# One VectorE sum placed earlier, two small TensorE products placed later, and the first low halves of the weights behind a statistics step, in a one-core vision layer

## The chip, the cores and the metric

The kernel runs on one NeuronCore of a Trainium2 chip. The metric is the device time of one execution in microseconds (us), lower is better. A profiled execution has a span, from its first to its last instruction, and a time of its own, which is a little longer than the span.

## The reference, cut to what matters

Three levels of image patches in Hilbert order are projected, the two coarse levels are interpolated to 256 positions, and the three are joined and fused; a class token is put in front (257 rows of 192 for each of 8 images). Then comes a layer with a long convolution done by FFT, and a layer of 8 experts of which each row uses 2.

```python
outs = [_level(x, idx, W, b, p, GP) for idx, W, b, p in Ws]
outs = [outs[0]] + [_interp_linear(o, n_tokens) for o in outs[1:]]
h = concatenate(outs, axis=-1) @ Wf.T + bf
h = concatenate([broadcast_to(cls_tok, ...), h], axis=1)

# attention part: y = causal convolution of u = layernorm(h) with K
P = exp(dA[:, :, None] * ell[None, None, :])
K = einsum('dn,dnl->dl', CB, P).real
y = irfft(rfft(u, n=2*L, axis=1) * rfft(K, n=2*L, axis=1).T[None], n=2*L, axis=1)[:, :L, :]
h = h + y

# experts: top 2 of 8, gelu between two products
top_p, top_i = top_k(softmax(x @ w_gate), 2)
h = h + sum over the two of  top_p * (gelu(x @ w_fc[e]) @ w_proj[e])     # x = layernorm(h)
```

## The kernel before, in words

Every engine has its program written out by hand, one block each for SyncE (SP), GpSimd (POOL), ScalarE (ACT), VectorE (DVE) and TensorE (PE), and each runs strictly in the order in which it is written; the engines are held together by semaphores (`wait_ge`, `then_inc`). No scheduler is involved. So the order of the work around the change is the order of the lines.

**Stage 1, tokens and the convolution's table (about 0 to 63 us).** POOL gathers the pixels of the finest level with 32 indirect DMAs (L597), 16 for the first half of the positions and 16 for the second (`raw0_in[1]`). ACT turns them by image (`by_image`, L722), PE transposes them (`turn_level0`, L1407), ACT copies them into `tok` (`turned`, L729). The coarse levels and the fused weights meet in `zt`: its lower 64 partitions are copied by ACT (L716), its upper 64 are a sum by DVE (L1026, from PSUM and from `z_shared`, which L1022 copies). PE's `fused(half)` (L1421) multiplies `tok` by `zt` and gives `h`, in four pairs of images; ACT copies each to SBUF (L756) and after the first half writes the class token (L761). `fused(0)` waits for both halves of `zt` (`z_sb` at 2).
In the same time ACT and DVE build the convolution's table as a product of a y table (`ytab`) and an x table (`xtab`). `part_done(k)` on DVE (L974) multiplies a quarter of `xtab` by its sines, 128x1536 elements. PE's 48 products of the table (L1449, two passes each in float32) wait for all four quarters (`xtab_ready` at 4). DVE then picks the wanted columns into `kd` (L1042 to L1046), and PE's L1461 turns `kd`. `bounds(n)` (L1374) are products over pieces of the expert weights, which bound their size; they stand between the others.

**Stage 2, the transforms (about 70 to 127 us).** L1470 gives the spectrum of K (`khat`), L1472 and L1473 give two zero-frequency rows (`k0`), all of which ACT copies out (L748, L749). Then for the four pairs of images c, PE does `transform(c)` (two halves f, 16 passes of L1486), DVE multiplies by `khat` (`products(c, f)`, six operations L1132 to L1139), PE does `inverse(c)` (L1530), and DVE's `second_stats(c)` adds the result to `h` (L1146, `h2_ready`) and takes mean and variance (L1150 to L1154, then `root` asks POOL for the root). `transform(c)` for c over 0 waits for `prod_ready` of the pair before, `inverse(1)` waits for `h2_ready` at 2, thus for `second_stats(0)`.
`high_parts` (ACT, L801) and `low_parts` (DVE, L1093) split expert weights into two float16 parts, in units; the low half of a unit waits for its high half (`piece_high`), which waits for the DMA of the unit. SP issues the first units only after `h_sb` reaches 9, and further ones when `piece_low` says that a room is free.

**Stage 3, routing and 40 blocks of expert work (about 127 us to the end).** PE is the engine that works there almost without a gap.

PE's order around `fused(0)` and `fused(1)` is L1374, `fused(0)`, two `bounds`, L1449, `turn_level0(1)`, two `bounds`, L1461, `fused(1)`, L1470, L1472, L1473, `transform(0)`. The line numbers are those of the kernel before.

Of the kernel before, what the change touches and what calls it, by code (L numbers as in the profile page):

```python
# [31 lines left out]
ACT = mybir.ActivationFunctionType  # L32
AX = mybir.AxisListType

P = 128
B, CH, IMG = 8, 3, 64
D = 192
# [151 lines left out]
def vit_layer(nc, t, out):  # L189

    with ExitStack() as ctx:
# [3 lines left out]
        def sem(name):  # L195
            return ctx.enter_context(nc.semaphore(name))
# [197 lines left out]
        def x_tiles(c):  # L394

            if c == B // 2:
# [42 lines left out]
        kps_ready, ksb_ready, khat_ps, khat_ready = (sem("kps_ready"), sem("ksb_ready"), sem("khat_ps"),  # L439
                                                     sem("khat_ready"))  # L440
        zs_ps, zs_sb, last_ready, h_copied = sem("zs_ps"), sem("zs_sb"), sem("last_ready"), sem("h_copied")
        t2_ps, t2_sb, t1_ps, t1_sb = sem("t2_ps"), sem("t2_sb"), sem("t1_ps"), sem("t1_sb")
# [213 lines left out]
        def _(act):  # L656
# [88 lines left out]
            def khat_copies():  # L745

                act.wait_ge(khat_ps, 1)
                nc.scalar.activation(khat[:, :, :].rearrange("p (x y) d -> p x (y d)", x=2), ps[:, 4:6, 0:2 * D], ACT.Copy)  # L748
                nc.scalar.activation(k0[:, :, :].rearrange("p k d -> p (k d)"), ps[0:B, 6, 0:2 * D],  # L749
                                     ACT.Copy).then_inc(khat_ready, 1)  # L750
# [93 lines left out]

            first_norm(1)
            act.wait_ge(u00_ps, 1)
            nc.scalar.activation(k0u[:, 1], ps[0:B, 5, 0:D], ACT.Copy).then_inc(u00_ready, 1)
# [49 lines left out]
        def _(dve):  # L897
# [112 lines left out]
            def root(what):  # L1010
# [7 lines left out]

            part_done(0)
            part_done(1)  # L1020
            dve.wait_ge(zs_ps, 1)
# [5 lines left out]
                            ps[ROW0:P, 0:4, 0:2 * D].rearrange("p g (b d) -> p g b d", b=2),  # L1027
                            bc(bc(z_shared[ROW0:P, :], 1, 2), 1, 4), ALU.add).then_inc(z_sb, 1)
            part_done(2)
            part_done(3)  # L1030
# [45 lines left out]
            def first_norm_last():  # L1076

                dve.wait_ge(h_sb, 9)
                own.link(v.bn_stats(stats[0:B, 16], h_last[:, :]))
                own.link(v.bn_aggr(mv[0:B, 16], stats[0:B, 16]))  # L1080
                n = root("last")
                dve.wait_ge(u00_ready, 1)
                own.inc(v.tensor_tensor(k0u[:, 1], k0u[:, 1], k0[:, 1], ALU.mult))
                dve.wait_ge(rstd_ready, n + 1)
                own.link(norm(16, B, h_last[:, :], u_last[:, :]))
                own.inc(v.tensor_tensor(k0u[:, 0], u_last[:, :], k0[:, 0], ALU.mult))
# [102 lines left out]
            products(1, 0)  # L1189
            products(1, 1)  # L1190
            first_norm_last()
            low_parts(0, 1, 2)
            n0 = second_stats(0)
            products(2, 0)
# [152 lines left out]
        def _(pe):  # L1347
# [119 lines left out]
            for kt in range(KT):  # L1467
                dst = ps[:, 4 + kt // 2, (kt % 2) * D:(kt % 2) * D + D]
                for b in range(2):
                    mm(dst, lhsT=fwd_k[:, b, kt * P:(kt + 1) * P], rhs=kt_sb[:, :, b], start=b == 0, stop=b == 1)  # L1470

            mm(ps[0:B, 6, 0:D], lhsT=C["half0"], rhs=ytab[:, 0, :, 0], start=True, stop=True)  # L1472
            mm(ps[0:B, 6, D:2 * D], lhsT=C["ones"], rhs=sm[:, 13], start=True, stop=True).then_inc(khat_ps, 1)  # L1473

# [15 lines left out]
            pe.wait_ge(four_in, 16 * 4)  # L1490
            transform(0)
            pe.wait_ge(trace_ready, 1)
            mm(ps[:, 7, 2 * P:2 * P + 2], lhsT=C["ones"][:, 0:1].broadcast_to([P, P]), rhs=squares[:, :], start=True,
# [225 lines left out]
```

## Time and profile before

| what | value |
|---|---|
| median of three runs | 340.57 us (339.25 to 341.82) |
| the profiled execution, its own time | 338.73 us |
| its span | 336.9 us |
| mean granted TensorE clock | 0.916 of full speed |
| PE busy | 284.8 us, 85% of the span |
| DVE busy | 227.9 us, 68% |
| ACT busy | 176.0 us, 52% |
| POOL busy | 174.5 us, 52% |

Busy time of an engine says how long it worked, not what held the kernel up. The chain that ended last is the list of the pieces of work, each of which released the next; a microsecond saved on it, and only there, can be saved on the whole. In a timeline a row has a start, a duration, the engine and line, and in brackets the idle time ahead of it with what ended that idle time ("issue" where the profile shows no releaser).

### The profile page before, as it was taken

The numbers are of one execution on the slowest core, as the hardware profiler recorded it, in microseconds if no ns is written. First come the engines' busy times: TensorE is split into PE (matmuls) and PEld (weight loads), VectorE is DVE, ScalarE is ACT, GpSimd is POOL, SyncE is SP. The second block draws the span as 40 slices with busy tenths as digits, with TensorE's granted clock in tenths as the row PEclk, the third lists the DMA queues.
The fourth block names the chain that finished last, engine by engine and source line by source line (L and its number), as shares of the span: only waits on it lengthen the run. The fifth ranks groups of instructions, "written<-read, shape, count | busy, mean of one in ns | idle before, by whom it ended". The sixth has DMA issues, their size and how long they took to land.

```text
span 336.9 us, 7369 instructions
## 1 busy us (share of the span) xinstructions
PE 284.8 (85%) x2480; PEld 220.1 (65%) x2480; DVE 227.9 (68%) x518; ACT 176.0 (52%) x271; POOL 174.5 (52%) x149
## 2 busy tenths in 40 slices
PE   0295997999999998158799999999999999999960
PEld 0295756985555656048477788888877888887840
DVE  3899999657969976999799945544444554454430
ACT  4899973544242387820578744444444444444420
POOL 4777778321001335304347666666666667666431
PEclk9996569899999999656799999999999999999995
DMA  6968376500073312762995223232332223332200
GB/s 188 290 141 318 74 258 230 222 3 0 2 216 112 98 67 70 214 196 56 337 323 135 39 40 50 32 51 42 51 58 39 43 42 43 48 47 26 20 3 0
DMA packets 22960, 35.59 MB, mean 106 GB/s; under 512 B 5206, under 2 KB 16332, under 8 KB 22926
## 3 DMA queue, kind: packets, MB, share of 16 engines
q1 hardware_dynamic: 13262, 26.77, 25.1%
q0 software_dynamic: 8960, 7.25, 14.0%
q10 hardware_dynamic: 704, 1.10, 1.1%
q8 instruction: 23, 0.38, 0.5%
q14 instruction: 11, 0.09, 0.1%
HBM read 29.52 MB, written 7.16 MB: 109 GB/s over the span
## 4 chain that ended last, share of the span: by engine, by line
PE 68%; ACT 10%; DVE 10%; DMA 5%; issue 3%; SPq 1%; POOL 1%; POOLq 0%; DVEq 0%; ACTq 0%
PE ps L1617 20%; PE ps L1632 12%; PE ps L1640 8%; PE ps L1627 6%; PE ps L1530 5%; PE ps L1486 3%; ACT wroom L677 2%; ACT wroom L688 2%; PE ps L1421 2%; PE ps L1609 2%; DMA sroom<-a_imag 2%; DMA sroom<-x_rows,idx 2%; DMA stage<-w_proj 2%; PE ps L1374 1%; DVE wroom L1093 1%
## 5 line engine op out<-in xcount | busy, mean ns | idle before, releaser
L637 POOL DMA_INDIRECT out<-sroom,idx x40 | 64.2, 1606 | 53.2 <-DVE sroom L1316 33.7
L1617 PE MATMUL ps<-wroom,sroom 128*128 x400 | 73.2, 331 | 3.1 <-issue 2.4
L1323 DVE SCALAR_TENSOR_TENSOR sroom<-ps,wsc,sroom 128x768 f16<-128x768 f32 x40 | 40.7, 1017 | 37.6 <-ACT sroom L888 37.6
L888 ACT ACTIVATE sroom<-ps,wsc 128x768 f16<-128x768 f32 x40 | 36.0, 900 | 50.2 <-PE ps L1640 50.2
L628 POOL DMA_INDIRECT sroom<-x_rows,idx x40 | 45.4, 1134 | 29.8 <-DVE idx L1291 17.9
L884 ACT ACTIVATE sroom<-ps,wsc 128x768 f32<-128x768 f32 x40 | 36.0, 900 | 44.0 <-PE ps L1617 44.0
L1617 PEld LDWEIGHTS ps<-wroom,sroom 128*128 128x128 f16 x400 | 38.8, 99 | 26.9 <-issue 6.3
L1632 PE MATMUL ps<-wroom,sroom 128*128 x480 | 46.5, 247 | 0.2 <-DVE sroom L1323 0.2
L597 POOL DMA_INDIRECT sroom<-px,id_sb x32 | 37.5, 1170 | 9.8 <-issue 9.8
L1632 PEld LDWEIGHTS ps<-wroom,sroom 128*128 128x128 f16 x480 | 37.5, 98 | 3.1 <-issue 0.5
L604 POOL TENSOR_TENSOR rstd<-veps,mhalf 128x2 f32<-128x2 f32 (+3 forms) x11 | 9.6, 877 | 56.7 <-DVE veps L1014 56.7
L1316 DVE TENSOR_SCALAR sroom<-ps,gate 128x192 f32<-128x192 f32 x40 | 16.7, 418 | 31.0 <-PE ps L1632 29.3
L1640 PE MATMUL ps<-cst,sroom 128*128 128x128 f32 x240 | 32.7, 273 | 0.0
L1627 PE MATMUL ps<-wroom,sroom 128*128 x240 | 26.6, 246 | 1.1 <-ACT sroom L888 1.1
L1640 PEld LDWEIGHTS ps<-cst,sroom 128*128 128x128 f32 x240 | 26.4, 141 | 0.0
L1530 PE MATMUL ps<-sroom,inv_sb 128*128 128x384 f32 x64 | 21.7, 491 | 0.8 <-DVE hroom L1146 0.8
L1486 PE MATMUL ps<-uroom,fwd_sb 128*128 128x384 f32 x64 | 21.8, 491 | 0.1
L1363 PE MATMUL ps<-wroom,sroom 128*48 128x128 f32 x64 | 8.7, 302 | 15.0 <-DVE wroom L949 15.0
L1627 PEld LDWEIGHTS ps<-wroom,sroom 128*128 128x128 f16 x240 | 19.5, 98 | 1.6 <-issue 1.3
L1363 PEld LDWEIGHTS ps<-wroom,sroom 128*48 128x48 f32 x64 | 8.3, 137 | 15.2 <-issue 15.0
L1530 PEld LDWEIGHTS ps<-sroom,inv_sb 128*128 128x128 f32 x64 | 11.8, 190 | 9.3 <-issue 2.1
L1486 PEld LDWEIGHTS ps<-uroom,fwd_sb 128*128 128x128 f32 x64 | 11.9, 190 | 9.0 <-DVE wroom L1135 0.7
(275 smaller groups left out, 481.6 us busy)
## 6 DMA issues: line engine op xcount, KB each, us to landing
stage<-w_fc SPq DMA_DIRECT2D x5, 512.0 KB, 4.1
stage<-w_proj SPq DMA_DIRECT2D x5, 512.0 KB, 5.4
stage<-w_proj SPq DMA_DIRECT2D x4, 576.0 KB, 4.9
uroom<-w_fc SPq DMA_DIRECT2D x4, 512.0 KB, 6.9
uroom<-w_proj SPq DMA_DIRECT2D x4, 512.0 KB, 4.3
x_rows<-sroom SPq DMA_DIRECT2D x2, 800.0 KB
sroom<-w_fc SPq DMA_DIRECT2D x4, 384.0 KB, 4.8
sroom<-w_fc SPq DMA_DIRECT2D x8, 192.0 KB, 4.4
```

Of the source, the lines that this page charges most:

```text
L597: nc.gpsimd.indirect_dma_start(raw0[:, half, g * B * 3:(g + 1) * B * 3], None, t["px0"], bass.IndirectOffsetOnAxis(ap=id0[:, half * GP + g ...
L628: nc.gpsimd.indirect_dma_start(xs[:, r, :], None, x_rows, bass.IndirectOffsetOnAxis(ap=idx[:, i:i + 1].bitcast(U32), axis=0), bounds_check ...
L637: nc.gpsimd.indirect_dma_start(out_rows, bass.IndirectOffsetOnAxis(ap=idx[:, i:i + 1].bitcast(U32), axis=0), o_sb[:, i % O_RING, :], None, ...
L884: nc.scalar.activation(hs[:, par].rearrange("p (k n) -> p k n", k=2), ps[:, 0:2, 0:H // 2], ACT.Gelu_apprx_tanh, scale=fc_back).then_inc(h ...
L888: nc.scalar.activation(hh[:, par].rearrange("p (k n) -> p k n", k=2), ps[:, 2:4, 0:H // 2], ACT.Copy, scale=h_scale).then_inc(hh_ready, 1)
L1323: v.scalar_tensor_tensor(out=hl[:, par].rearrange("p (k n) -> p k n", k=2), in0=ps[:, 2:4, 0:H // 2], scalar=h_scale, in1=hh[:, par].rearr ...
L1486: ins = mm(ps[:, 2 * f + k, 0:2 * D], lhsT=fwd[:, m, kt * P:(kt + 1) * P], rhs=u[:, m, 2 * c:2 * c + 2, :], start=m == 0, stop=m == 1)
L1530: ins = mm(ps[:, y_bank(c) + lt, 0:2 * D], lhsT=inv[:, kt, lt * P:(lt + 1) * P], rhs=yhat[:, kt, 2 * c:2 * c + 2, :], start=kt == 0, stop= ...
L1617: ins = mm(ps[:, half, 0:H // 2], lhsT=x3[:, par, x * P:(x + 1) * P], rhs=fc16[:, bass.ds(e * H + (w * N_FC + half * (H // 2)), H // 2)], ...
L1627: mm(ps[:, 5 + par, 0:D], lhsT=hh[:, par, k * P:(k + 1) * P], rhs=pj16[:, bass.ds(e * HT * D + (N_PJ + k * D), D)], start=k == 0, stop=False)
L1632: ins = mm(ps[:, 5 + par, 0:D], lhsT=hidden[:, par, k * P:(k + 1) * P], rhs=pj16[:, bass.ds(e * HT * D + k * D, D)], start=False, stop=k = ...
L1640: ins = nc.tensor.transpose(ps[:, 2 + k // 3, (k % 3) * P:(k % 3 + 1) * P], hs[:, par, k * P:(k + 1) * P], ident)
```

## The change

Four edits, all of them of order. (1) On DVE the copy of `z_shared` and the sum into `zt` are written ahead of the first two x products (`part_done(0)` and `part_done(1)`), so that all four x products follow them. (2) On PE the two zero-frequency products go from ahead of `transform(0)` to behind it. They get a semaphore of their own (`k0_ps`, `k0_ready`); `khat_ps` is now given by the last product of the spectrum. (3) On ACT the copy of these two rows goes from `khat_copies` to behind `first_norm(1)`, and DVE waits for it ahead of the first product that reads it. (4) On DVE `second_stats(0)` is written ahead of `low_parts(0, 1, 2)`.

```diff
@@ ACT
                 act.wait_ge(khat_ps, 1)
-                nc.scalar.activation(khat[:, :, :].rearrange("p (x y) d -> p x (y d)", x=2), ps[:, 4:6, 0:2 * D], ACT.Copy)
-                nc.scalar.activation(k0[:, :, :].rearrange("p k d -> p (k d)"), ps[0:B, 6, 0:2 * D],
+                nc.scalar.activation(khat[:, :, :].rearrange("p (x y) d -> p x (y d)", x=2), ps[:, 4:6, 0:2 * D],
                                      ACT.Copy).then_inc(khat_ready, 1)
...
             first_norm(1)
+            act.wait_ge(k0_ps, 1)
+            nc.scalar.activation(k0[:, :, :].rearrange("p k d -> p (k d)"), ps[0:B, 6, 0:2 * D], ACT.Copy).then_inc(k0_ready, 1)
             act.wait_ge(u00_ps, 1)
@@ DVE
-            part_done(0)
-            part_done(1)
             dve.wait_ge(zs_ps, 1)
             v.tensor_copy(z_shared[ROW0:P, :], ps[ROW0:P, 6, 0:D]).then_inc(zs_sb, 1)
...
                             bc(bc(z_shared[ROW0:P, :], 1, 2), 1, 4), ALU.add).then_inc(z_sb, 1)
+            part_done(0)
+            part_done(1)
             part_done(2)
             part_done(3)
...
                 n = root("last")
+                dve.wait_ge(k0_ready, 1)
                 dve.wait_ge(u00_ready, 1)
...
             first_norm_last()
+            n0 = second_stats(0)
             low_parts(0, 1, 2)
-            n0 = second_stats(0)
             products(2, 0)
@@ PE
-                    mm(dst, lhsT=fwd_k[:, b, kt * P:(kt + 1) * P], rhs=kt_sb[:, :, b], start=b == 0, stop=b == 1)
-
-            mm(ps[0:B, 6, 0:D], lhsT=C["half0"], rhs=ytab[:, 0, :, 0], start=True, stop=True)
-            mm(ps[0:B, 6, D:2 * D], lhsT=C["ones"], rhs=sm[:, 13], start=True, stop=True).then_inc(khat_ps, 1)
+                    ins = mm(dst, lhsT=fwd_k[:, b, kt * P:(kt + 1) * P], rhs=kt_sb[:, :, b], start=b == 0, stop=b == 1)
+            ins.then_inc(khat_ps, 1)
...
             transform(0)
+            mm(ps[0:B, 6, 0:D], lhsT=C["half0"], rhs=ytab[:, 0, :, 0], start=True, stop=True)
+            mm(ps[0:B, 6, D:2 * D], lhsT=C["ones"], rhs=sm[:, 13], start=True, stop=True).then_inc(k0_ps, 1)
             pe.wait_ge(trace_ready, 1)
```

DVE's program at the end of stage 1, before (the first row is the last of the y table, the last are the statistics of `h`):

```order
L1001 TENSOR_TENSOR sroom<-sroom,wroom 128x192 [waits vec_own]
L974 TENSOR_TENSOR wroom<-wroom 128x1536 [waits xsin_ready,xenv_ready] x2
L1022 COPY sroom<-ps 64x192 [waits zs_ps]
L1026 TENSOR_TENSOR sroom<-ps,sroom 64x1536 [waits z_sb,z_ps,zs_sb]
L974 TENSOR_TENSOR wroom<-wroom 128x1536 [waits xsin_ready,xenv_ready] x2
```

And now; lines 974, 1034 and 1042 of before are 976, 1036 and 1044 of the changed kernel:

```order
L1003 TENSOR_TENSOR sroom<-sroom,wroom 128x192 [waits vec_own]
L1022 COPY sroom<-ps 64x192 [waits zs_ps]
L1026 TENSOR_TENSOR sroom<-ps,sroom 64x1536 [waits z_sb,z_ps,zs_sb]
L976 TENSOR_TENSOR wroom<-wroom 128x1536 [waits xsin_ready,xenv_ready] x4
L1036 BN_STATS stats<-hroom 128x6 [waits h_sb] x8
```

The two rows of the z sum (L1022, L1026) moved from between the x products to ahead of all four.

DVE's program in stage 2, between `first_norm_last` and `products(2, 0)`, before:

```order
L1083 TENSOR_TENSOR sroom<-sroom,k 8x192 [waits u00_ready]
L1006 TENSOR_SCALAR u_last<-h_last,mv,rstd 8x192 [waits rstd_ready]
L1086 TENSOR_TENSOR sroom<-u_last,k 8x192 [waits vec_own]
L1093 SCALAR_TENSOR_TENSOR wroom<-sroom,wsc,wroom 128x768 [waits piece_high] x2
L1093 SCALAR_TENSOR_TENSOR wroom<-stage,wsc,wroom 128x1152 [waits piece_high]
L1146 TENSOR_TENSOR hroom<-hroom,ps 128x384 [waits y_ps] x2
L1150 BN_STATS stats<-hroom 128x6 [waits h2_ready]
L1150 BN_STATS stats<-hroom 128x6 x3
L1154 BN_AGGR mv<-stats 128x2 [waits vec_own]
L1154 BN_AGGR mv<-stats 128x2 x3
```

And now (1083, 1006, 1086, 1093 and 1146 of before are 1086, 1008, 1089, 1096 and 1149):

```order
L1086 TENSOR_TENSOR sroom<-sroom,k 8x192 [waits u00_ready,k0_ready]
L1008 TENSOR_SCALAR u_last<-h_last,mv,rstd 8x192 [waits rstd_ready]
L1089 TENSOR_TENSOR sroom<-u_last,k 8x192 [waits vec_own]
L1149 TENSOR_TENSOR hroom<-hroom,ps 128x384 [waits y_ps] x2
L1153 BN_STATS stats<-hroom 128x6 [waits h2_ready]
L1153 BN_STATS stats<-hroom 128x6 x3
L1157 BN_AGGR mv<-stats 128x2 [waits vec_own]
L1157 BN_AGGR mv<-stats 128x2 x3
L1016 TENSOR_SCALAR veps<-mv 128x2x2 [waits vec_own]
L1096 SCALAR_TENSOR_TENSOR wroom<-sroom,wsc,wroom 128x768 [waits piece_high] x2
```

The adds and statistics of the first pair moved ahead of the three low halves, and the first of these rows waits for `k0_ready` too.

PE's program around the first transform, before:

```order
L1470 MATMUL ps<-wroom 128x192 [waits fk_in,kt_ready]
L1470 MATMUL ps<-wroom 128x192 x7
L1472 MATMUL ps<-wroom,cst 8x192
L1473 MATMUL ps<-sroom,cst 8x192
L1486 MATMUL ps<-uroom,fwd_sb 128x384 [waits h_sb,u_ready,four_in]
L1486 MATMUL ps<-uroom,fwd_sb 128x384 x3
L1486 MATMUL ps<-uroom,fwd_sb 128x384 [waits h_sb]
L1486 MATMUL ps<-uroom,fwd_sb 128x384 x3
L1493 MATMUL ps<-squares,cst 128x2 [waits trace_ready]
```

And now (the products of the spectrum, 1470, are 1473; 1472 and 1473 are 1493 and 1494; 1486 is 1487; 1493 and 1496 are 1496 and 1499):

```order
L1473 MATMUL ps<-wroom 128x192 [waits fk_in,kt_ready]
L1473 MATMUL ps<-wroom 128x192 x7
L1487 MATMUL ps<-uroom,fwd_sb 128x384 [waits h_sb,u_ready,four_in]
L1487 MATMUL ps<-uroom,fwd_sb 128x384 x3
L1487 MATMUL ps<-uroom,fwd_sb 128x384 [waits h_sb]
L1487 MATMUL ps<-uroom,fwd_sb 128x384 x3
L1493 MATMUL ps<-wroom,cst 8x192
L1494 MATMUL ps<-sroom,cst 8x192
L1496 MATMUL ps<-squares,cst 128x2 [waits trace_ready]
```

The two products of 8x192 moved behind the eight of `transform(0)`, where the product of the squares follows them.

## Rows read from the trace of the kernel before

**Rows 1.** Page, the chain that ended last, shares of the span by line
```profile
PE ps L1617 20%; PE ps L1632 12%; PE ps L1640 8%; PE ps L1627 6%; PE ps L1530 5%; PE ps L1486 3%; ACT wroom L677 2%; ACT wroom L688 2%; PE ps L1421 2%; PE ps L1609 2%; DMA sroom<-a_imag 2%; DMA sroom<-x_rows,idx 2%; DMA stage<-w_proj 2%; PE ps L1374 1%; DVE wroom L1093 1%
```

**Rows 2.** Timeline of DVE, 51 to 70 us: start, duration, line, tile, idle before
```profile
51.79 3.42 DVE L974 TENSOR_TENSOR wroom<-wroom 128x1536 f32<-128x1536 f32 x2
...
55.63 1.76 DVE L1026 TENSOR_TENSOR sroom<-ps,sroom 64x1536 f32<-64x1536 f32 x1
57.42 3.43 DVE L974 TENSOR_TENSOR wroom<-wroom 128x1536 f32<-128x1536 f32 x2
63.91 2.18 DVE L1034 BATCH_NORM_STATS2 stats<-hroom 128x6 f32<-128x192 f32 x8 [3.06 <-ACT hroom L761]
67.00 0.62 DVE L1042 TENSOR_SCALAR wroom<-ps,cst 128x384 f32<-128x384 f32 x1
```

**Rows 3.** Timeline of ACT, the z copy and the second turn of pixels
```profile
51.51 1.44 ACT L716 ACTIVATE sroom<-ps 64x1536 f32<-64x1536 f32 x1 [2.24 <-PE ps L1432]
...
65.22 0.60 ACT L722 ACTIVATE hroom<-sroom 128x384 f32<-128x384 f32 x1 [1.34 <-DMA sroom<-px,id_sb]
```

**Rows 4.** Timeline of PE, 54 to 74 us (two passes are two instructions)
```profile
54.20 1.08 PE L1374 MATMUL ps<-stage 128*128 128x128 bf16 x16
57.50 4.28 PE L1421 MATMUL ps<-sroom 128*128 128x192 f32 x16 [2.22 <-issue]
...
62.85 2.83 PE L1449 MATMUL ps<-wroom 128*32 128x128 f32 x96
65.97 1.92 PE L1407 MATMUL ps<-cst,hroom 128*48 128x128 f32 x16 [0.29 <-ACT hroom L722]
67.81 1.09 PE L1374 MATMUL ps<-stage 128*128 128x128 bf16 x16
69.63 1.03 PE L1461 MATMUL ps<-cst,wroom 128*32 128x32 f32 x96 [0.73 <-DVE wroom L1046]
70.59 2.87 PE L1421 MATMUL ps<-sroom 128*128 128x192 f32 x16
```

**Rows 5.** Windows of 2 us: busy times, granted clock (PEclk), DMA share, GB/s
```profile
58.00:60.00 2.00, 2.00 (x11) 2.00 (x10) 2.00 (x2) 0.98 (x2) 2.00 (x1) 0.68 1.03 421
60.00:62.00 2.00, 2.00 (x11) 1.83 (x10) 0.85 (x1) 0.68 (x2) 1.36 (x2) 0.50 1.02 386
```

**Rows 6.** Timeline of POOL, the last three pixel gathers
```profile
56.33 0.94 POOL L597 DMA_INDIRECT sroom<-px,id_sb  x1 [0.31 <-issue]
57.58 2.42 POOL L597 DMA_INDIRECT sroom<-px,id_sb  x1 [0.30 <-issue]
60.31 1.36 POOL L597 DMA_INDIRECT sroom<-px,id_sb  x1 [0.30 <-issue]
```

**Rows 7.** Line 597, the pixel gathers: from issue to landing
```profile
DMA to landing us min/median/max: 2.4/4.6/7.1
```

**Rows 8.** Chain that ended last, in order of time, around the first transforms
```profile
76.06 0.78 PE ps L1472 x2
76.84 0.33 PE ps L1473 x2
...
85.89 0.04 issue
```

**Rows 9.** Timeline of DVE, low halves of the first units and what follows
```profile
96.93 1.02 DVE L1093 SCALAR_TENSOR_TENSOR wroom<-sroom,wsc,wroom 128x768 f16<-128x768 f32 x1 [0.71 <-ACT wroom L801]
...
100.33 1.42 DVE L1093 SCALAR_TENSOR_TENSOR wroom<-stage,wsc,wroom 128x1152 f16<-128x1152 f32 x1 [0.76 <-ACT wroom L801]
101.67 1.01 DVE L1146 TENSOR_TENSOR hroom<-hroom,ps 128x384 f32<-128x384 f32 x2
...
104.38 0.55 DVE L1132 TENSOR_TENSOR sroom<-ps,khat 128x384 f32<-128x384 f32 x1
```

**Rows 10.** Timeline of PE, transform(2) and inverse(1)
```profile
96.67 5.32 PE L1486 MATMUL ps<-uroom,fwd_sb 128*128 128x384 f32 x16
102.83 5.40 PE L1530 MATMUL ps<-sroom,inv_sb 128*128 128x384 f32 x16 [0.83 <-DVE hroom L1146]
```

More of the change, by code:

```diff
@@ L440, in vit_layer @@
                                                      sem("khat_ready"))
+        k0_ps, k0_ready = sem("k0_ps"), sem("k0_ready")
         zs_ps, zs_sb, last_ready, h_copied = sem("zs_ps"), sem("zs_sb"), sem("last_ready"), sem("h_copied")
```

## The prediction

> **What bounds the kernel now.** I read first the page's shares of the chain that ended last [rows 1]: two fifths lie on TensorE's products of the expert blocks, which the change does not touch. What it touches lies between 51 and 105 us, and there I read the timelines of the engines beside each other and ask at each wait of TensorE (PE) who ended it.
>
> The first such wait is 2.22 us ahead of `fused(0)` at 57.50 [rows 4]. Its row says only "issue", but the times tell it: VectorE (DVE) runs two x products from 51.79 and only then the copy and the sum for `zt`, which ends at 55.63 + 1.76 = 57.39 [rows 2], 0.1 us ahead of PE's start. The second is 0.73 us ahead of L1461, which waits for DVE's `kd`. The third is 0.83 us ahead of `inverse(1)` at 102.83 [rows 10], ended by DVE's add of `second_stats(0)` (L1146), which stood behind three low halves [rows 9]. Between them PE is busy, so the change can give at most what these waits hold, plus what PE works slower for want of clock.
>
> **The change part by part.**
>
> *The z sum first.* DVE comes free for it at 51.79. The copy is short (it fits between 55.21 and 55.63, thus about 0.4), so it ends at 52.2. The sum then waits for ACT's half of `z`, which ends at 51.51 + 1.44 = 52.95 [rows 3]; it runs from 53.0 to 54.8. PE finishes the products in front of `fused(0)` at 54.20 + 1.08 = 55.28 [rows 4]. So `fused(0)` starts at 55.3 and not at 57.50: 2.2 us earlier, and the stall of 2.22 is gone from there.
>
> Where does it go? The four x products now run back to back behind the sum, 2 x 3.43 = 6.86 us [rows 2], to 61.65; before, they ended at 60.85. L1449 waits for the last. PE has meanwhile done `fused(0)` in 2.87 (the full-clock price, that of the second half at 70.59) and two bounds in 1.09 [rows 4], to 59.2, and stands idle 2.5 us until 61.7. Before, L1449 began at 62.85. So of 2.2 us about 1.15 is left here, and the idle time has moved, not vanished.
>
> The clock is the first thing this can cost. Before, PE stood idle 2.2 us and then the granted clock fell: 0.68 in the window from 58, 0.50 in the next [rows 5], which is 1.2 of 2.4 GHz. `fused(0)` took 4.28 where its twin took 2.87, so the fall cost at least 1.4; I take 1.7 for it with the bounds behind, which were slow too. Now the same kind of idle time, slightly longer, stands ahead of L1449 (2.83 at full clock). If the clock falls again, L1449 ends at 61.7 + 2.83 + 1.7 = 66.2; if it holds, at 64.5.
>
> Then two paths meet at L1461 (69.63 before). By DVE: the statistics of `h` start at 61.65 (x products done; ACT has written `h` by then), 3.1 us later (63.91 to 67.00 before [rows 2]) `kd` can start, if L1449 is done: at 64.75 or at 66.2. Its four operations took 67.00 to 69.6, 2.6 us, so `kd` is ready at 67.35 or 68.8. By PE: L1407 waits for the pixels of the second half, turned by ACT at 65.22 after a wait for DMA [rows 3], and starts at 65.97; with the bounds PE is done at 67.81 + 1.09 = 68.90. If L1449 ends at 66.2, L1407 starts there and PE is done at 69.15. So L1461 starts at 69.2 with the clock fallen (0.45 us earlier than before) and at 68.9 with the clock held (0.73 earlier), whatever the 2.2 us were. The pixel gathers are the second stop.
>
> Do the gathers move too? A gather alone takes 0.94 us of GpSimd (POOL), and took that at 56.33, beside the sum, which reads PSUM. The next, at 57.58, began just inside an x product and ended at 60.00, 0.86 after the end of that product (59.14); the last, at 60.31, ended at 61.67, 0.82 after the end of the last x product (60.85) [rows 2, 6]. So I read: a gather that starts inside an x product waits for the end of that one and then needs 0.84. With DVE idle or on PSUM from 51.9 to 54.8, two of the last five gathers fall there and take 0.94, and the three left start at about 54.9, 57.7 and 59.4 and end 0.84 after x products' ends at 56.5, 58.2 and 59.95: the last at 60.8, 0.87 earlier. The Trainium skill, SBUF — State Buffer, section SBUF: two separate sides, has this as an exclusive lock: a VectorE operation with two SBUF inputs keeps a GpSimd operation that reads SBUF out until it ends. By that rule the last gather would be issued about 0.87 us earlier, as by the rows. Whether it lands earlier is open: it was issued 60.31 and waited for until 65.22, 4.9 us, near the median of 4.6 [rows 7], with the DMA engines full (share 1.02, 386 GB/s [rows 5]). Bounds: 0 and 0.87; I take 0.4, and it counts only if the clock holds, since otherwise L1449 is the later one. So this edit gives 0.45 (clock falls) or 0.73 + 0.4 = 1.1 (clock holds), with 1.6 as its top.
>
> *Zero-frequency products behind the transform.* They are 0.78 + 0.33 = 1.11 us [rows 8] and PE still does them, so PE's sum of work is the same. What gets earlier by 1.1 is `transform(0)`, and with it DVE's first products. PE waited for those only by a hair: 0.04 in the chain at 85.89 [rows 8], 0.09 of idle time in all. The gain is 0.1, bounds 0 and 0.1. The new copy on ACT and its wait stand where ACT sat idle; DVE reads `k0` 10 us later. Without the cover nothing is lost beyond the copy's half a microsecond.
>
> *Statistics ahead of the low halves.* The adds of `second_stats(0)` wait only for `inverse(0)`, which ended at 96.67 [rows 10]; DVE came free at 96.93 - 0.71 = 96.22 [rows 9]. So `h2_ready` reaches 2 by about 97.7 in place of 102.7, and PE, free at 102.0, no longer waits: 0.83 gained, and no more, since PE is then the later one by 4 us. The price: the three low halves start after the statistics (adds 1.0, then 1.7) at 99.4 and, their high halves ready by then or soon, run 3.5 us without the three waits of about 0.7 each. `products(2, 0)` follows at 102.9 in place of 104.38 [rows 9], so DVE is ahead as well. SP's loads for the next units wait for `piece_low`: the first is released about 2.5 us later, the third about 1, and ACT comes to those units only 17 us later, behind two pairs' norms. POOL's root of 1 us may meet the low halves on the port of above; DVE has 1.5 us in hand for it.
>
> *Sum.* From 105 us on PE works without a gap up to 126, and the routing and the blocks follow it, so what PE gains at 102.8 is kept. With the clock falling at L1449: 0.45 + 0.1 + 0.83 = 1.4 us. The profiled execution took 338.73 (span 336.9 and 1.8 around it); it would take 337.3. It is 1.84 under the median of the runs shown, 340.57, on which scale I forecast 339.2.
>
> **The rivals.**
> *The clock holds.* For it: whether it falls after 2.5 us of idle time is known from one case only (2.2 us, it fell), and 0.73 us ahead of L1461 did not bring it down. Then 1.1 + 0.1 + 0.83 = 2.0, with the gathers' full 0.87 it is 2.5: 338.6, down to 338.1. The Trainium skill, TensorE: Matmul & The Clock Gate, section What's actually happening, says that the clock is throttled by default and released by sustained work; by that rule idle time moved from one place to another of the same stretch buys little, as in the likeliest case.
> *The gathers starve: slower.* Four x products stand in a row now, and POOL could fail to get in between any two. Then the last three gathers are issued after 61.65 and end at 62.5, 63.7 and 65.0, 3.3 us later than before, and L1407 starts up to 3.3 late; L1461 at 72.2 is 2.6 late, and less 0.93 this is 1.7 us slower: 342.3. It decides once the pixels land more than 1.65 us later than before (0.73 + 0.93). Against it: both late gathers got in at the first end of an operation [rows 2, 6].
> *It doesn't do what it says.* The wait of 0.83 comes back at `transform(3)` or `inverse(2)` if DVE's low halves end late, for which the unit's DMA would have to land 2.5 us later; and the stage-1 gain is lost if the pixels land late by 0.7. No change: 340.6.
> *More than the sum.* A slow-clock stretch is worth about 1.7 us wherever it stands. If the earlier start also takes one away in the routing or the first blocks: 2.0 + 1.7 = 3.7 faster, 336.9.
>
> **How the numbers follow.** Clock falls, 339.2: 0.47. Clock holds, 338.1 to 338.6: 0.28. No change: 0.10. Slower by starved gathers: 0.07. More than the sum: 0.08. The range for 8 in 10: down to 336.7 (the held clock's best with most of such a stretch), up to 341.3 (no change, with half of the 2.6 us by which the three runs differ). A measurement of this kernel tells about 1% (3.4 us) from no change. Faster by more than that comes from the last case and the tail of the second, 0.12; slower by more from the tail of starved gathers and of moved clock stretches, 0.05; within it 0.83.
>
> **What would show it.** Right: `fused(0)` at 55.3 in 2.9 us; an idle time of 2 to 3 us ahead of L1449, which starts near 61.7 and takes 4 to 5 us at half clock (2.8 if held); L1461 near 69; no wait ahead of `inverse(1)`; the low halves without waits ahead of them; `inverse(1)` at 101.4 for 102.83. Wrong: a gather across two x products, L1407 later than 66.5, a new wait ahead of `transform(3)`, or blocks that start by another amount than `inverse(1)` moved.

## The result and the profile after

| what | before | changed |
|---|---|---|
| median of four runs | 339.91 us | 334.46 us (332.89 to 335.43) |
| ratio | | 0.9861, 95% interval 0.9822 to 0.9901 |
| the profiled execution, its own time | 338.73 us | 335.33 us |
| its span | 336.9 us | 333.5 us |
| mean granted TensorE clock | 0.916 | 0.925 |

The kernel became 1.4% faster, 4.7 us by the ratio (5.5 us between the medians); between the two traces it is 3.4 us. The forecast was 1.4 us, and 334.46 lies under the range of 336.7 to 341.3.

The page of the changed kernel, the shares of its chain by line, beside [rows 1] (1620 is 1617 of before, 1533 is 1530, 1452 is 1449; the add L1146 is in neither list, nor are the low halves here):

```profile
PE ps L1620 19%; PE ps L1635 11%; PE ps L1643 7%; PE ps L1533 6%; PE ps L1487 6%; PE ps L1630 6%; ACT wroom L678 2%; ACT wroom L689 2%; PE ps L1612 2%; DMA sroom<-x_rows,idx 2%; DMA sroom<-a_imag 2%; DMA out<-sroom,idx 2%; PE ps L1377 2%; DMA uroom<-w_proj 1%; PE ps L1452 1%
```

DVE's timeline of the changed kernel answers to [rows 2, 9]: the sum (L1026) ahead of the four x products, the statistics at once behind them, and the low halves (L1096) behind the adds of `second_stats(0)` (L1149), without a wait ahead of them.

```profile
52.83 1.76 DVE L1026 TENSOR_TENSOR sroom<-ps,sroom 64x1536 f32<-64x1536 f32 x1 [1.04 <-ACT sroom L717]
54.62 6.76 DVE L976 TENSOR_TENSOR wroom<-wroom 128x1536 f32<-128x1536 f32 x4
61.30 2.17 DVE L1036 BATCH_NORM_STATS2 stats<-hroom 128x6 f32<-128x192 f32 x8
...
66.04 0.62 DVE L1044 TENSOR_SCALAR wroom<-ps,cst 128x384 f32<-128x384 f32 x1 [1.68 <-PE ps L1452]
...
95.69 0.55 DVE L1149 TENSOR_TENSOR hroom<-hroom,ps 128x384 f32<-128x384 f32 x1 [1.12 <-PE ps L1533]
...
97.94 1.94 DVE L1096 SCALAR_TENSOR_TENSOR wroom<-sroom,wsc,wroom 128x768 f16<-128x768 f32 x2
99.80 1.41 DVE L1096 SCALAR_TENSOR_TENSOR wroom<-stage,wsc,wroom 128x1152 f16<-128x1152 f32 x1
101.13 0.55 DVE L1135 TENSOR_TENSOR sroom<-ps,khat 128x384 f32<-128x384 f32 x1
```

PE's timeline of the changed kernel answers to [rows 4, 10]:

```profile
54.87 2.81 PE L1424 MATMUL ps<-sroom 128*128 128x192 f32 x16
...
59.00 0.63 PE L1377 MATMUL ps<-uroom 128*128 128x128 bf16 x8 [0.71 <-DMA uroom<-w_proj]
61.48 4.49 PE L1452 MATMUL ps<-wroom 128*32 128x128 f32 x96 [1.85 <-issue]
65.91 1.95 PE L1410 MATMUL ps<-cst,hroom 128*48 128x128 f32 x16
67.79 1.09 PE L1377 MATMUL ps<-stage 128*128 128x128 bf16 x16
68.81 1.03 PE L1464 MATMUL ps<-cst,wroom 128*32 128x32 f32 x96
...
82.17 5.43 PE L1487 MATMUL ps<-uroom,fwd_sb 128*128 128x384 f32 x16
...
95.49 5.32 PE L1487 MATMUL ps<-uroom,fwd_sb 128*128 128x384 f32 x16
100.65 5.32 PE L1533 MATMUL ps<-sroom,inv_sb 128*128 128x384 f32 x16
```

`fused(0)` runs at 54.87 in 2.8 us. ACT's half of `zt` came late in this execution, as in the one of before: it ended at 52.69, and the sum on DVE waited 1.04 us for it.

```profile
51.25 1.44 ACT L717 ACTIVATE sroom<-ps 64x1536 f32<-64x1536 f32 x1 [2.29 <-PE ps L1435]
```

The idle time moved behind it, and in this execution the granted clock fell there, at the table products, which took 4.49 us. The windows of the changed kernel (columns as in [rows 5]) show it, two windows later than before:

```profile
60.00:62.00 2.00, 0.52 (x20) 0.55 (x24) 2.00 (x4) 0.00 (x0) 0.00 (x0) 0.98 1.03 401
62.00:64.00 2.00, 2.00 (x47) 2.00 (x40) 1.97 (x14) 0.41 (x1) 0.00 (x0) 0.50 0.74 261
64.00:66.00 2.00, 2.00 (x49) 1.80 (x41) 0.32 (x4) 0.19 (x1) 1.49 (x1) 0.66 0.04 12
```

The last gathers and the turn of the pixels on POOL and ACT, beside [rows 3, 6]: POOL was done at 58.87, not at 61.67, and ACT could turn at 63.59, not at 65.22. Three gathers began in the stretch without x products and took 0.94 to 0.95 us each; the forecast had two.

```profile
54.48 0.95 POOL L598 DMA_INDIRECT sroom<-px,id_sb  x1 [0.30 <-issue]
55.73 1.47 POOL L598 DMA_INDIRECT sroom<-px,id_sb  x1 [0.30 <-issue]
57.50 1.37 POOL L598 DMA_INDIRECT sroom<-px,id_sb  x1 [0.30 <-issue]
```

```profile
63.59 0.60 ACT L723 ACTIVATE hroom<-sroom 128x384 f32<-128x384 f32 x1 [3.81 <-DMA sroom<-px,id_sb]
```

Where the 3.4 us between the traces lie: the y table ended 0.5 us earlier by itself (51.39 for 51.87); from there to L1461 0.3; from L1461 to the first expert block 1.4 (90.09 to 88.66); from there to the end 1.15. In the last piece block 1's ten products took 1.80 us, where those of before took 3.37 at the low clock. One row of each trace:

```profile
164.50 3.37 PE L1617 MATMUL ps<-wroom,sroom 128*128 x10 [0.61 <-issue]
```

```profile
162.48 1.80 PE L1620 MATMUL ps<-wroom,sroom 128*128 x10 [0.64 <-issue]
```

So one pair of traces explains 3.4 of 4.7 us, and 1.6 of the 3.4 (the y table's 0.5 and the last piece's 1.15) lie outside the stretches in which work was moved. The experiments ask what is the edits' and what is the clock's.

### The profile page after: what moved, and what is told of

Read it like the earlier page. It is cut to its first block, busy times and chain, and to the rows that moved or that the text cites. A ratio compares the mean times of both kernels' runs of the same rounds, so it can differ in the third digit from the quotient of the medians.

```text
span 333.5 us, 7370 instructions
## 1 busy us (share of the span) xinstructions
PE 282.4 (85%) x2480; PEld 219.0 (66%) x2480; DVE 227.0 (68%) x518; ACT 176.5 (53%) x271; POOL 173.6 (52%) x149
## 4 chain that ended last, share of the span: by engine, by line
PE 72%; ACT 9%; DMA 7%; DVE 6%; issue 3%; SPq 1%; POOL 1%; POOLq 0%; DVEq 0%
PE ps L1620 19%; PE ps L1635 11%; PE ps L1643 7%; PE ps L1533 6%; PE ps L1487 6%; PE ps L1630 6%; ACT wroom L678 2%; ACT wroom L689 2%; PE ps L1612 2%; DMA sroom<-x_rows,idx 2%; DMA sroom<-a_imag 2%; DMA out<-sroom,idx 2%; PE ps L1377 2%; DMA uroom<-w_proj 1%; PE ps L1452 1%
## 5 line engine op out<-in xcount | busy, mean ns | idle before, releaser
L1620 PE MATMUL ps<-wroom,sroom 128*128 x400 | 71.6, 326 | 3.6 <-issue 2.7
L629 POOL DMA_INDIRECT sroom<-x_rows,idx x40 | 46.4, 1161 | 29.8 <-DVE idx L1294 17.9
L1635 PE MATMUL ps<-wroom,sroom 128*128 x480 | 46.5, 247 | 0.2 <-DVE sroom L1326 0.2
L605 POOL TENSOR_TENSOR rstd<-veps,mhalf 128x2 f32<-128x2 f32 (+3 forms) x11 | 10.4, 944 | 56.5 <-DVE veps L1016 56.5
L598 POOL DMA_INDIRECT sroom<-px,id_sb x32 | 34.6, 1081 | 9.8 <-issue 9.8
L1630 PE MATMUL ps<-wroom,sroom 128*128 x240 | 26.6, 246 | 1.1 <-ACT sroom L890 1.1
```

What stands on the lines that cost most here:

```text
L598: nc.gpsimd.indirect_dma_start(raw0[:, half, g * B * 3:(g + 1) * B * 3], None, t["px0"], bass.IndirectOffsetOnAxis(ap=id0[:, half * GP + g ...
L629: nc.gpsimd.indirect_dma_start(xs[:, r, :], None, x_rows, bass.IndirectOffsetOnAxis(ap=idx[:, i:i + 1].bitcast(U32), axis=0), bounds_check ...
L1620: ins = mm(ps[:, half, 0:H // 2], lhsT=x3[:, par, x * P:(x + 1) * P], rhs=fc16[:, bass.ds(e * H + (w * N_FC + half * (H // 2)), H // 2)], ...
L1630: mm(ps[:, 5 + par, 0:D], lhsT=hh[:, par, k * P:(k + 1) * P], rhs=pj16[:, bass.ds(e * HT * D + (N_PJ + k * D), D)], start=k == 0, stop=False)
L1635: ins = mm(ps[:, 5 + par, 0:D], lhsT=hidden[:, par, k * P:(k + 1) * P], rhs=pj16[:, bass.ds(e * HT * D + k * D, D)], start=False, stop=k = ...
```

## The experiments

Every time is beside runs of the kernel before on the same chip, whose medians were 338.15, 338.28 and 338.34 us.

**The changed kernel again, and with its idle time filled.** The second one's edit:

```diff
-            for n in range(14, 16):
+            for n, spare in ((14, 5), (15, 15)):
                 bounds(n)
+                for _ in range(spare):
+                    nc.tensor.transpose(ps[:, 4, 0:P], ident, ident)
```

> The changed kernel again, beside the kernel before on one chip. Theory A (three edits add up as the two traces show: 0.5 from the z sum, 0.35 from the zero-frequency products, 1.0 from the statistics, and the rest of the 4.7 us is stretches of slow clock that fell otherwise): the trace shows inverse(1) 1.9 to 2.2 us earlier, and the time is 2 to 4 us lower. Theory B (the whole 4.7 us is real work off the path that the traces so far do not show): 4.5 us or more lower, with the routing or the blocks shorter at the same clock.

> The changed kernel with 20 transposes of the identity on TensorE in the idle time around the last bound ahead of the 48 table products; their result is read by nobody. Theory C (the clock falls because TensorE idles there, and the pixels now land early enough): the 48 products take 2.8 us in place of 4.5, L1461's counterpart starts 1.5 us earlier than in the changed kernel, and all that follows too: 1.5 us faster than the changed kernel. Rival (the pixels' landing or the picks bound L1461): it starts less than 0.5 us earlier. Rival (the clock there is not set by this idle time): the 48 products stay at 4.5.

Measured: 334.29 us, ratio 0.9892 (0.9868 to 0.9916), and with the fill 333.89 us, 0.9868 (0.985 to 0.9885), 0.4 us less where 1.5 was expected; the two intervals overlap. PE's timeline of the changed kernel in this profiled execution:

```profile
53.73 2.84 PE L1424 MATMUL ps<-sroom 128*128 128x192 f32 x16 [1.41 <-issue]
56.40 1.08 PE L1377 MATMUL ps<-uroom 128*128 128x128 bf16 x16
60.52 2.83 PE L1452 MATMUL ps<-wroom 128*32 128x128 f32 x96 [3.04 <-issue]
63.28 1.95 PE L1410 MATMUL ps<-cst,hroom 128*48 128x128 f32 x16
65.16 1.09 PE L1377 MATMUL ps<-stage 128*128 128x128 bf16 x16
66.18 1.03 PE L1464 MATMUL ps<-cst,wroom 128*32 128x32 f32 x96
```

The same kernel, with even more idle time (3.04 us) ahead of the table products, kept its clock: 2.83 us for 4.49. And then L1461's counterpart starts 14.75 us behind the end of the y table (51.43), where it was 17.42 in the first trace. Nothing held it at 17: ACT turned the pixels at 61.83 and was done 0.8 us before PE wanted them. The clock is 1.7 of the difference. The other 1.0 is ACT's half of `zt`: here it was done at 49.27, the sum on DVE waited for nobody, and the table products started 9.1 us behind the y table, not 10.1.

```profile
51.86 1.76 DVE L1026 TENSOR_TENSOR sroom<-ps,sroom 64x1536 f32<-64x1536 f32 x1
```

```profile
47.83 1.44 ACT L717 ACTIVATE sroom<-ps 64x1536 f32<-64x1536 f32 x1 [0.18 <-PE ps L1435]
...
61.83 0.61 ACT L723 ACTIVATE hroom<-sroom 128x384 f32<-128x384 f32 x1 [3.16 <-DMA sroom<-px,id_sb]
```

In all twelve traces behind the first two ACT's half was ready before DVE wanted it. The filled kernel's profiled execution gave 14.75 too.

**The edits one by one.** Each is the hunk of the change that its name says.

> Only the z sum ahead of the x products. Theory A: fused(0) at 55.3 and in 2.9 us, the 48 table products slow (4.5), L1461 0.5 us earlier than before; 0.5 us faster in the trace, 0 to 2 in the time as the clock holds or falls. Theory B: most of the 4.7 us, 3 or more.

> Only second_stats(0) ahead of the three low halves. Theory A: no idle time ahead of inverse(1), which starts 0.8 to 1.0 us earlier relative to transform(2); 0.8 to 1.0 us faster. Rival (the wait comes back at transform(3) or inverse(2)): the same time as before.

> Only the zero-frequency products behind the first transform. Theory A: transform(1) no longer waits for DVE's products between its halves, 0.3 us gained there, and nothing else moves, since inverse(1) still waits for the low halves, which hang on the DMA that follows the last column: 0.3 us at most, within 0.2% of before. Rival (its worth is larger, because DVE's products come 1.1 us earlier): inverse(1) 0.8 us earlier or more.

> The changed kernel without the zero-frequency edit. Theory A (the edits add up): inverse(1) starts 0.3 us later in relation to the 48 table products than in the changed kernel; time 0.3 us over the changed kernel, 3.3 us under before. Rival (the zero-frequency edit works only together with the others, and carries more): over 1 us slower than the changed kernel.

| kernel | median | ratio to before, 95% interval |
|---|---|---|
| z sum alone | 336.99 | 0.9951 (0.9925 to 0.9976) |
| statistics ahead of low halves alone | 337.49 | 0.9987 (0.9969 to 1.0004) |
| zero-frequency products alone | 338.39 | 0.9989 (0.9963 to 1.0015) |
| z sum and statistics | 335.18 | 0.9891 (0.9855 to 0.9927) |

The z sum alone is 1.7 us faster, and its interval leaves out no change. At L1461 its trace gained 1.8 us where 0.5 was expected (15.98 us behind the y table for 17.76), although the table products were slow as expected (4.07). The times of the other two alone are not told from no change, but the traces tell them apart, since behind L1461 every trace is at full clock until the routing. From L1461 to the first expert block it is 90.09 us before, 90.22 with the fill of before that follows below, 90.23 with the z sum alone, 89.04 with the statistics alone, 89.47 with the zero-frequency products alone, 89.02 with z sum and statistics, and 88.64 to 88.68 in the seven traces of kernels with all three edits, and in the one below with a late gather. So the statistics give 1.05 there, the zero-frequency products 0.36 on top (0.6 alone). PE's rows of the kernel with the statistics alone: no wait ahead of `inverse(1)`, and 5.16 us from `transform(2)` to it where before it was 6.16 [rows 10].

```profile
96.59 5.32 PE L1486 MATMUL ps<-uroom,fwd_sb 128*128 128x384 f32 x16
101.75 5.32 PE L1530 MATMUL ps<-sroom,inv_sb 128*128 128x384 f32 x16
```

The wait did not come back at `transform(3)`. With the zero-frequency products alone, a wait of 0.57 us stayed at `inverse(1)`, as expected, and `transform(1)` took 5.43, the unbroken time, for 5.78. Their sum with the z sum (1.7 + 0.4 + 0.4 = 2.5 us by the medians' ratios) is under what all three give together (3.0 to 4.7 in the three comparisons); the intervals are wide enough for that. Behind L1461 the traces show the opposite, and little of it: 1.05 and 0.6 alone, 1.43 together, since the zero-frequency products alone already shorten the wait at `inverse(1)`, from 0.83 to 0.57, which the statistics edit removes whole.

**Filling the idle time of the kernel before.**

```diff
             for n in range(10, 14):
                 bounds(n)
+            for _ in range(9):
+                mm(ps[0:ROW0, 6, 2 * P:3 * P], lhsT=ident[:, 0:ROW0], rhs=ident, start=True, stop=True)
             pe.wait_ge(t0_sb, 1)
```

> The kernel before, with nine products of the identity on TensorE (64 columns of weights, results read by nobody) in the idle time ahead of fused(0). It fills the idle time and removes no wait. Theory C (the clock falls for that idle time): fused(0) takes 2.9 us in place of 4.3; the 48 table products start at once behind it or at the end of the x products (60.9), L1461 follows 0.7 to 2 us earlier than before, 0.5 to 1.5 us faster. Rival (the gain of the z edit is the start of fused(0) and not the clock): the time of before within 0.3 us.

Measured: 338.27 us, ratio 0.9996 (0.9972 to 1.0019). The fill ran too early: in this execution the bounds in front were done sooner, and idle time of 3.07 us stood behind it all the same. `fused(0)` was slow again.

```profile
51.70 2.18 PE L1439 MATMUL ps<-cst 128*64 128x128 f32 x18
56.94 4.20 PE L1421 MATMUL ps<-sroom 128*128 128x192 f32 x16 [3.07 <-issue]
```

So this run does not test the clock's part; that a fill of 2.2 us alone brings nothing is all it says.

**Dummy products in the routing.** The edit puts `beside(100)` ahead of the ranks and `beside(45)` behind them.

> The changed kernel with 100 dummy products ahead of the ranks and 45 behind them on TensorE, in idle times of 6.6 and 3.4 us of the routing. Theory A (the part of the 4.7 us beyond the three edits is clock in the routing and the first blocks): the stretch from the ranks to the first block runs at full clock, the 34 slot products take 1.4 us for 2.8 and the ranks 0.6 for 1.25, no slow product in block 1; 1.5 to 2.5 us faster than the changed kernel. Rival (there other engines and DMA bound): the same time within 0.5 us.

Measured: 334.59 us, 0.9891 (0.986 to 0.9922), the changed kernel's time. The ranks took 0.76 us for 1.25, but PE then waited longer for DVE (1.86 us for 0.84 ahead of the slot products), and from L1461 to the first block it was 88.64 us, as without the dummies: the clock of the routing is not on the path. The slot products still took 2.83.

**The changed kernel and the fill once more, a late gather, and all fills together.** The late gather is one line on POOL, and the fourth kernel adds to the first fill 100 dummies ahead of the ranks, 58 behind them and 46 for 20 ahead of the slot products:

```diff
                 for g in range(GP):
+                    if half and g == GP - 1:
+                        pool.wait_ge(xtab_ready, 4)
                     nc.gpsimd.indirect_dma_start(
```

> The changed kernel once more, for a second profile and a tighter time. Theory D (two levels: the clock either falls ahead of the 48 table products or holds): from the end of the y table to L1461's counterpart it is either about 14.8 us (held, as in one trace of this kernel) or about 17.4 (fallen, as in the other); everything from there to the first block takes 88.7 us either way; time 3.5 to 4 us under before. Rival (the edits alone, with the clock always falling): 17.4 us again and about 2 us under before.

> The changed kernel with the 20 transposes of the identity ahead of the table products, once more. Theory D: the clock holds there in every execution, so 14.8 us from the end of the y table to L1461's counterpart and times without the upper half of the changed kernel's; 0.3 to 1.0 us under the changed kernel's median. Rival (the fill does not decide the clock): the same times and spread as the changed kernel.

> The changed kernel, with one wait added on GpSimd: the last pixel gather starts only when the last x product is done, as late to it as in the kernel before. If the pixels' landing is the second stop, as the prediction had it: L1407's counterpart starts where the pixels are turned, 1 to 2 us later than the table products end in a held clock, L1461's counterpart comes 17.0 us or more behind the y table, and half or more of the z edit's gain is lost, 1 to 2 us slower than the changed kernel. If not (slack between the landing and the table products' end): under 0.5 us slower.

> The changed kernel with the 20 transposes ahead of the table products and with dummy products in all idle times of the routing: 100 ahead of the ranks, 58 behind them and 46 in place of 20 ahead of the 34 slot products. If the slot products are the one piece of TensorE in the routing that others wait for: they take 1.4 us for 2.8, and the time is 1.4 us under the filled kernel's, 332.5 on the last chip's scale. Rival (the clock is not held even so, or the dummies delay the slot products): within 0.5 us of the filled kernel.

| kernel | median | ratio to before, 95% interval |
|---|---|---|
| changed kernel | 335.18 | 0.9911 (0.9881 to 0.9941) |
| with the fill | 333.75 | 0.987 (0.9838 to 0.9901) |
| with the last gather late | 335.94 | 0.9924 (0.9898 to 0.9951) |
| with all fills | 335.19 | 0.9907 (0.9872 to 0.9943) |

The changed kernel's trace brought what no theory had: the slow clock fell on `fused(0)`, 4.52 us, and it cost nothing, for PE still waited 1.36 us behind it; L1461's counterpart came at 14.74 us again.

```profile
53.88 4.52 PE L1424 MATMUL ps<-sroom 128*128 128x192 f32 x16 [1.88 <-issue]
58.22 1.10 PE L1377 MATMUL ps<-uroom 128*128 128x128 bf16 x16
60.68 2.83 PE L1452 MATMUL ps<-wroom 128*32 128x128 f32 x96 [1.36 <-issue]
...
66.34 1.03 PE L1464 MATMUL ps<-cst,wroom 128*32 128x32 f32 x96
```

With the same slow `fused(0)` the filled kernel lost 0.8 us (15.52), because the fill then delayed the table products: they started at 61.89, and the x products had ended at 61.02. "The clock holds there in every execution" is half refuted by it: the table products were fast in both profiled executions of the filled kernel, but not by a clock that never fell. Its medians are the lowest in both comparisons, yet its intervals overlap the changed kernel's, so it is not shown to be better.

The late gather: PE waited for the pixels, with a slow clock at the table products in this execution as well.

```profile
60.63 4.05 PE L1454 MATMUL ps<-wroom 128*32 128x128 f32 x96 [3.04 <-issue]
65.65 1.92 PE L1412 MATMUL ps<-cst,hroom 128*48 128x128 f32 x16 [0.96 <-ACT hroom L725]
67.50 1.09 PE L1379 MATMUL ps<-stage 128*128 128x128 bf16 x16
68.53 1.03 PE L1466 MATMUL ps<-cst,wroom 128*32 128x32 f32 x96
```

```profile
64.91 0.60 ACT L725 ACTIVATE hroom<-sroom 128x384 f32<-128x384 f32 x1 [6.13 <-DMA sroom<-px,id_sb]
```

ACT turned them at 64.91, 3 us later than in the changed kernel beside it (61.89), and PE idled 0.96 us. That is 13.36 us behind the end of the y table, where the first trace of before has 13.35, and L1461's counterpart came 16.98 us behind it, where the prediction's held clock has 17.0 (68.9 less 51.87). So with the pixels as late as the prediction took them, its second stop is there and stands where it said. In the changed kernel they are not as late: in its traces with table products at full clock, with and without the fill, they were turned 0.3 to 1.9 us before PE wanted them. The time rose by 0.8 us by the medians, less than expected, and the two intervals overlap.

All fills together gave no gain over the changed kernel. The slot products took 2.83 us at a mean granted clock of 0.90, where they took 2.82 to 2.84 at 0.50 in the traces without dummies; they are bound by something else than the clock, and no run says what. Their row, and the windows around them:

```profile
146.18 2.83 PE L1605 MATMUL ps<-sroom 128*128 128x40 f16 x34 [0.41 <-DVE sroom L1279]
```

```profile
140.00:146.00 6.00, 5.14 (x89) 4.79 (x86) 5.57 (x17) 0.91 (x1) 0.00 (x0) 1.00 0.86 272
146.00:149.00 3.00, 2.82 (x36) 2.83 (x37) 2.83 (x7) 0.00 (x0) 0.00 (x0) 0.91 0.04 12
```

## Why the prediction was wrong

The table puts the fourteen traces side by side: from the end of the y table on DVE to L1461 or its counterpart, with the durations of `fused(0)` and of the 48 table products in brackets (2.8 and 2.8 at full clock).

| order | kernels and traces |
|---|---|
| z sum behind two x products | before 17.76 (4.28, 2.83); fill 17.69 (4.20, 2.83); statistics alone 18.08 (4.60, 2.83); zero-frequency alone 18.95 (5.46, 2.83) |
| z sum first, clock slow at neither or at `fused(0)` | changed 14.75 (2.84, 2.83) and 14.74 (4.52, 2.83); fill 14.75 (2.84, 2.83) and 15.52 (4.52, 2.83); all fills 14.74 (2.84, 2.83) |
| z sum first, clock slow at the table products | z alone 15.98 (2.84, 4.07); dummies in routing 16.40 (2.84, 4.47); changed, first trace 17.42 (2.81, 4.49); z sum and statistics 17.50 (2.84, 5.34); late gather 16.98 (2.84, 4.05) |

*The z sum first: the direction and the first half were right, the size failed.* `fused(0)` at about 55.3 (54.87), 2.9 us long (2.81), idle time ahead of the table products, these near 61.7 (61.48): as forecast. The step that failed is "The pixel gathers are the second stop". The prediction took from one trace of before that the pixels are turned at 65.22, let that move by 0.87 at most, and so capped the gain with the clock held at 1.1, top 1.6. The gain there is 3.0 us (17.76 to 14.75). 0.73 of it was in the forecast without any move of the pixels; two terms make up the rest.

The larger is the pixels, about 1.5 us. Behind the y table ACT turned them at 13.35 in the trace of before; the prediction allowed 12.5; with the z sum first and no gather delayed it was 12.2 in the first trace and 10.1 to 11.1 in the eight others. Two reasons show in the rows. The last gather was done 8.1 us behind the y table and not 9.8 (7.5 in the first trace; forecast 8.9), and from its start to the turn it took 3.3 to 4.3 us in the eight others, 4.9 before and 6.1 in the first trace. Even in the old order the pixels were no fixed stop: with the statistics alone ACT turned them at 63.70, right behind its class token row, and PE waited 1.29 us for `kd`. Without the pixels the prediction's own sum for a held clock ends at 67.45, 15.6 us behind the y table. The late gather, which puts them back, gives 16.98.

The smaller is the start of the sum, 0.75 us. The prediction let it wait for ACT's half of `zt` (52.95), which is so in the first two traces only. Without that wait the table products start 9.1 us behind the y table and not 9.8 (61.7 less 51.87), and the gathers behind the sum are issued earlier by the same amount. 15.6 less 0.75 is 14.85, the 14.75 of the traces within 0.1. What makes ACT's half late in an execution is not shown.

In the slow-clock case the forecast was a gain of 0.45. The four traces with slow table products and no late gather gave 0.34 (the first, with ACT's half late), 0.26 (table products of 5.34), 1.36 and 1.78.

*The clock.* Forecast: it falls at the table products, 0.47, or holds, 0.28. Of the seven traces with the z sum first and nothing filled ahead of them, five have them slow, one has `fused(0)` slow and one neither; of the three with the fill none has them slow. Seven and three are too few to show that the fill does it. What the prediction priced wrong is "A slow-clock stretch is worth about 1.7 us wherever it stands": in the old order `fused(0)` was slow in all four traces (4.2 to 5.5 us) and others waited for it; in the new order one slow `fused(0)` of 4.52 us cost nothing, because idle time behind it took it up. The granted clock fell in this stretch in 11 of the 14 traces. The Trainium skill, TensorE: Matmul & The Clock Gate, section What's actually happening, has the clock throttled by default and released by activity; the traces agree in that it falls where PE waits, but 3.04 us of idle time was followed by a fallen clock in some executions and by a full one in another. From that rule the prediction had it that moving idle time buys little; here the z sum bought 0.3 to 3.0 us at L1461.

*The gathers starve* did not happen. The rule read from [rows 2, 6], that a gather waits for the end of the running x product, held: in the first trace the gather at 55.73 ended at 57.20, about 0.9 behind the end of the first x product at 56.3. One more gather than forecast began just ahead of the x products (54.48) and ran free in 0.95. The Trainium skill, SBUF — State Buffer, section SBUF: two separate sides, has this as an exclusive lock that whoever starts first holds, and the other fully blocks. For a gather that comes second the trace agrees; in the other direction it does not show it: the x product that started at 54.62, inside that gather, took 1.75 us like the three behind it.

*Zero-frequency products: forecast 0.1 (bounds 0 and 0.1), measured 0.36.* The step "PE waited for those only by a hair" failed too: the 0.04 of the chain was not the whole wait. `transform(1)` took 5.78 before and 5.43 after, the same as `transform(0)` before; the difference of the two rows was the wait.

*Statistics ahead of low halves: forecast 0.83, measured 1.05 alone and 1.2 beside the z sum* (90.23 to 89.02). The place, the missing wait and the cover behind it were right.

*After 105 us*: what PE gained at `inverse(1)` was kept to the first block, as forecast. Beyond it, "More than the sum" had the mechanism at 0.08 of chance: a slow stretch less in block 1 (3.37 to 1.80). It is not shown to belong to the change: block 1 was slow in the traces of before, of z sum alone and of zero-frequency alone, and also in four with a fill or a late gather, and fast in the others, the statistics alone among them. Of the eight kernels' traces without fill, dummies or late gather, block 1 is slow in the three without the statistics edit and fast in the five with it, and the stretch from the first block to the end is 177.2 to 177.5 us in the three and 176.0 to 176.8 in the five. But the time of the statistics edit alone leaves no room for this: its interval ends at 1.05 us faster, which the wait in stage 2 uses up.

Sum of what the traces show: the z sum on average 2.0 us (18.12 over the four traces of the old order to 16.13 over the six of the new one without fill ahead of the table products and without late gather), the other two 1.4, together 3.4. The three comparisons of the changed kernel gave 4.7, 3.7 and 3.0, and 3.4 us lies within each interval, at the edge of the first. So that the first result lay as low as 334.46 is in part chance, and 0.7 us of it is scale, since the forecast's 339.2 stood on 340.57 for before and the four runs gave 339.91; but 3.0 and 3.4 are far from 1.4 as well. What stays open is why the slow stretch falls now on one piece and now on another, why the pixels and ACT's half of `zt` come sooner in one execution than in another, and whether block 1's slow stretch belongs to the change.

## What to carry to other kernels

Before a wait is named as the second stop behind the one removed, ask how firm it is: a DMA's landing seen in one trace is a sample, so is the end of another engine's work, and the neighbouring engine's chain that ends within a microsecond may be the real one. A run that delays the suspect on purpose by one wait shows what it costs when it is late, and its slack shows whether it is. Where the order allows it, let idle time stand behind the piece that runs slow, and not ahead of the one that others wait for; one trace here shows such a slow piece costing nothing. And price a wait by the difference of two like rows (5.78 against 5.43), not by the chain's last step.

## What was unexpected of the hardware

The changed kernel ran its 48 table products in 2.83 us in two profiled executions and in 4.49 us in a third, and kernels with the same order there took 4.05 to 5.34 us. The granted clock fell to 1.2 GHz after PE had idled 1.88 us (at `fused(0)`, the changed kernel once more) and after 2.22 us (before), and stayed at 2.4 GHz through 3.04 us (the changed kernel again). The 34 slot products of 128x40 took 2.82 to 2.84 us at a granted clock of 0.50 and 2.83 us at 0.90, 83 ns each.
